# Five stacked graph layers on one core: ScalarE normalises the last two layers' results and copies the mask for every head and layer

**Profile.** How to read it: one execution, slowest core, us unless ns; L and a number is a source line. 1 busy time by engine, 2 the same in 40 slices (tenths; PEclk the granted TensorE clock), 3 DMA queues, 4 the chain that set the end, 5 groups by cost and what they waited for, 6 DMA issues and landing times.

```text
span 1454.5 us, 32128 instructions
## 1 busy us (share of the span) xinstructions
PE 1319.1 (91%) x11200; PEld 1230.4 (85%) x11200; DVE 1266.4 (87%) x3123; ACT 1074.6 (74%) x2657; POOL 966.9 (66%) x935
## 2 busy tenths in 40 slices
PE   7787999999999999999999999999999999999774
PEld 6676988988998898899898899889888989988663
DVE  6776899999999999999999999998999999899753
ACT  1477787887887787787778788777878878777621
POOL 1266667677777767676776767777676777777541
PEclk9798999999999999999999999999999999999986
DMA  6466375554747475575656546574646547565400
GB/s 192 116 125 134 81 142 102 125 121 98 158 98 138 101 134 118 109 144 108 144 96 136 115 107 127 110 153 95 142 98 124 120 102 158 96 124 100 83 3 27
DMA packets 339840, 167.42 MB, mean 115 GB/s; under 512 B 280672, under 2 KB 311008, under 8 KB 339680
## 3 DMA queue, kind: packets, MB, share of 16 engines
q1 hardware_dynamic: 339680, 165.37, 55.5%
HBM read 22.69 MB, written 8.39 MB: 21 GB/s over the span
## 4 chain that ended last, share of the span: by engine, by line
PE 61%; DVE 23%; ACT 8%; issue 5%; DMA 1%; SPq 1%; POOL 0%; DVEq 0%; POOLq 0%
PE bank L625 15%; PE bank L626 13%; PE bank L627 13%; DVE bank L1054 4%; PE bank L753 3%; DVE stats L1062 3%; PE bank L723 3%; PE bank L663 3%; PE bank L737 2%; DVE y L1079 2%; PE bank L708 2%; PE bank L769 2%; ACT prob L823 2%; DVE head_max L1086 2%; DVE neg_max L1016 2%
## 5 line engine op out<-in xcount | busy, mean ns | idle before, releaser
L850 ACT ACTIVATE p<-bank,head_max 128x256 f16<-128x256 f32 x512 | 214.3, 472 | 72.6 <-DVE head_max L1086 70.3
L1188 POOL TENSOR_TENSOR p<-xt,p 128x512 f16<-128x512 f32 x128 | 149.4, 1167 | 133.9 <-ACT xt L852 129.8
L1188 POOL TENSOR_TENSOR p<-prob,p 128x512 f16<-128x512 f32 x128 | 149.2, 1166 | 129.7 <-PE bank L770 91.9
L1194 POOL TENSOR_TENSOR rstd<-var_eps,half 128x2 f32<-128x2 f32 x160 | 113.6, 710 | 157.9 <-DVE var_eps L1073 149.6
L1153 POOL TENSOR_TENSOR xres<-xres,row_b 128x512 f32<-128x512 f32 x160 | 204.8, 1280 | 12.6
L1151 POOL TENSOR_TENSOR xres<-y,row_g 128x512 f32<-128x512 f32 x160 | 205.3, 1283 | 7.2 <-DVE y L1079 7.2
L1086 DVE TENSOR_REDUCE head_max<-bank 128x2 f32<-128x512 f32 x256 | 174.5, 682 | 33.1 <-PE bank L753 30.1
L625 PE MATMUL bank<-v,xt_hi 128*128 128x256 f32 x512 | 154.0, 301 | 16.7 <-DVE xt_lo L1030 16.1
L625 PE MATMUL bank<-xt_hi,wh_qk 128*128 128x256 f32 x512 | 155.5, 304 | 9.3 <-DVE xt_lo L974 5.9
L1079 DVE TENSOR_SCALAR y<-bank,mean_var,rstd 128x256 f32<-128x256 f32 x320 | 156.2, 529 | 6.1 <-POOL rstd L1194 5.9
L626 PE MATMUL bank<-g_hi,xt_hi 128*128 128x256 f32 x512 | 146.7, 286 | 0.0
(11 more groups left out here) (166 smaller groups left out, 4868.1 us busy)
## 6 DMA issues: line engine op xcount, KB each, us to landing
stack<-parts SPq DMA_DIRECT2D x512, 128.0 KB, 2.5
xin<-in_x SPq DMA_DIRECT2D x32, 256.0 KB, 3.1
adj_sb<-in_adj SPq DMA_DIRECT2D x32, 256.0 KB, 3.2
out<-xres SPq DMA_DIRECT2D x32, 256.0 KB, 2.4
p_t<-p SPq DMA_TRANSPOSE x256, 3.1
xt<-in_weights SPq DMA_DIRECT2D x8, 256.0 KB, 3.0
prob<-in_weights SPq DMA_DIRECT2D x7, 256.0 KB, 3.8
row_g<-in_rows SPq DMA_DIRECT2D x5, 128.0 KB, 3.0
```

The lines of the kernel that those rows point to most:

```text
L850: act.activation(p16[s][:, r % 2, c, 0, :], two(s, 0)[:, c, :], ACT.Exp, bias=head_max[s][:, r // 2, c, r % 2:r % 2 + 1])
L1188: pool.tensor_tensor(p16[s][:, r % 2, :, 1, :], p32[s][r % 2][:, :, :], p16[s][:, r % 2, :, 0, :], ALU.subtract).then_inc(head_lo[s], 1)
```

**Timings so far.**

- time, median of 3 runs (lowest to highest): 1459.77 us (1457.22 to 1462.36)
- the profiled execution: its own time, its span: 1456.36 us, 1454.5 us
- mean granted clock of TensorE: 0.976
- PE busy: 1319.1 us (91%)
- DVE busy: 1266.4 us (87%)
- ACT busy: 1074.6 us (74%)
- POOL busy: 966.9 us (66%)
- chain that ended last, by engine: PE 61%; DVE 23%; ACT 8%; issue 5%

**Task.**

```python
def _L0_gnn_ref(x, adj, Wq, Wk, Wv, Wo, bo, gamma, beta):      # layers 0 and 4
    Q = x @ Wq
    K = x @ Wk
    V = x @ Wv
    sc = jnp.einsum('bld,bmd->blm', Q, K) * scale
    mask = adj == 0
    sc = jnp.where(mask, -jnp.inf, sc)
...
    w = jax.nn.softmax(sc, axis=-1)
    out = jnp.einsum('blm,bmd->bld', w, V)
    y = x + out @ Wo + bo
    return layer_norm(y, gamma, beta)
...
x = _L0_gnn_ref(x, adj, ...)
x = _L1_gnn_ref(x, adj, ...)      # eight heads
x = _L2_gnn_ref(x, adj, ...)      # two layers: layers 2 and 3
x = _L3_gnn_ref(x, adj, ...)      # same form as layer 0, own weights
```

**Modification.** The mask matmuls on TensorE are gone: ScalarE copies the mask for layers 0 and 4 (`LAID`) and for head 0 (`lay -1`) as it did for the others. For layers 3 and 4 (`ACT_NORM`) VectorE makes one small value per row, shift = -mean * rstd, and ScalarE writes y = rstd * x + shift. The tables of all five engines are written anew; the repeated one of ScalarE is shown (y, o and z are the pairs of three ages), the others change in the same manner: the steps' places within the repeated part move, the set of steps of the other engines stays, but for steps that do nothing for a layer.

```diff
@@ -17,7 +17,8 @@
 EPS = 1e-5
 LO = 32
 FIRST = 1
-LAID = (2, 3)
+ACT_NORM = (3, 4)
+LAID = (0, 2, 3, 4)
 
 F32 = mybir.dt.float32
 F32R = mybir.dt.float32r
...
     "ACT": steps_of("""
-z0 score 4, z0 probs 4, o1 values 1, o0 probs 1, y0 turn 0, z1 turn 3, o1 head_exp 0, o1 lay 0, z1 project 3
-z1 relay 3, o1 head_exp 1, z1 values 3, o1 lay 1, y0 project 0, z1 score 3, y0 values 0, o0 turn 2, z1 probs 3
-o1 head_exp 2, o1 lay 2, y0 score 0, o1 head_exp 3, y0 probs 0, o1 lay 3, o0 project 2, o0 relay 2, o0 values 2
-o1 head_exp 4, z1 turn 4, o0 score 2, o1 lay 4, o0 probs 2, o1 head_exp 5, y0 turn 1, o1 lay 5, z1 project 4
-y0 project 1, o1 head_exp 6, o1 lay 6, z1 values 4, o0 turn 3, z1 score 4, y0 values 1, z1 probs 4
-o1 head_exp 7, o0 project 3, o0 relay 3, y0 head_exp 0, y1 turn 0, y0 lay 0, o0 values 3, o0 score 3
-y0 head_exp 1, o0 probs 3, y0 lay 1, y1 project 0, y0 head_exp 2, o1 probs 1, y0 lay 2, y1 values 0, y1 score 0
-y0 head_exp 3, o0 turn 4, y0 lay 3, y1 probs 0, y0 head_exp 4, y0 lay 4, o0 project 4, o1 turn 2, y0 head_exp 5
-y0 lay 5, o0 values 4, o1 project 2, o1 relay 2, y0 head_exp 6, o1 values 2, y1 turn 1, y0 lay 6, o1 score 2
-y0 head_exp 7, o1 probs 2, y1 project 1
+o1 turn 1, z1 score 2, z0 values 4, o0 head_exp 7, z1 probs 2, o1 project 1, z0 score 4, o1 lay -1, z0 probs 4
+o1 values 1, o0 probs 1, y0 turn 0, z1 turn 3, o1 head_exp 0, o1 lay 0, z1 project 3, z1 relay 3, z0 norm 4
+z1 values 3, o1 head_exp 1, y0 project 0, z1 score 3, o1 lay 1, y0 relay 0, z1 probs 3, y0 values 0, o0 turn 2
+o1 head_exp 2, y0 score 0, o1 lay 2, o0 project 2, y0 probs 0, o0 relay 2, o1 head_exp 3, o0 values 2, o1 lay 3
+z1 norm 3, o0 score 2, z1 turn 4, o1 head_exp 4, o0 probs 2, o1 lay 4, z1 project 4, o1 head_exp 5, o1 lay 5
+z1 relay 4, y0 turn 1, z1 values 4, o1 head_exp 6, z1 score 4, o1 lay 6, y0 project 1, z1 probs 4, o0 turn 3
+y0 lay -1, y0 values 1, o1 head_exp 7, o0 project 3, o0 relay 3, y1 turn 0, y0 head_exp 0, o0 values 3, y0 lay 0
+o0 score 3, z1 norm 4, o0 probs 3, y0 head_exp 1, y1 project 0, y0 lay 1, y1 relay 0, y1 values 0, y0 head_exp 2
+y0 lay 2, o1 probs 1, y1 score 0, y0 head_exp 3, o0 norm 3, y0 lay 3, y1 probs 0, o0 turn 4, y0 head_exp 4
+y0 lay 4, o1 turn 2, o0 project 4, y0 head_exp 5, y0 lay 5, o1 project 2, o0 relay 4, o1 relay 2, o1 values 2
+y0 head_exp 6, y0 lay 6
 """, AGES),
...
@@ -420,6 +425,7 @@
         mean_var = per_slot("mean_var", [C, 2])
         var_eps = per_slot("var_eps", [C])
         rstd = per_slot("rstd", [C])
+        shift = per_slot("shift", [C])
         wait_cell = per_slot("wait_cell", [1])
 
         beta_wide = sb("beta_wide", [2, C, LO + 1])
@@ -491,6 +497,11 @@
 
         def use(s, i):
             return i * 2 + s // PAIR
+
+        def factors(i, l):
+
+            each = [2 if k in ACT_NORM else 1 for k in range(LAYERS)]
+            return i * sum(each) + sum(each[:l]) + 1
 
         def inverses(i, l):
             return i * 6 + {0: 1, 2: 3, 3: 5, 4: 6}[l]
@@ -744,14 +755,11 @@
                 u, dst, q = use(s, i), two(s, 0), r // 2
                 if r % 2 == 0:
                     pe.wait_ge(stacked[s][q % 2], u * 128 + 64 * (q // 2) + 64)
-                if r == 0:
-                    pe.matmul(bank[s][0][:, :], identb[:, :], mask[s][:, :, :].rearrange("p c n -> p (c n)"), start=True, stop=False)
-                else:
-
-                    pe.wait_ge(mask_laid[s], u * (HEADS - 1) + r)
+
+                pe.wait_ge(mask_laid[s], u * HEADS + r + 1)
                 for c in range(C):
                     mm = pe.matmul(dst[:, c, :], stack[s][:, q % 2, 0, r % 2, c * P:(c + 1) * P],
-                                   stack[s][:, q % 2, 1, r % 2, :], start=False, stop=(c == C - 1), skip_group_check=(r > 0))
+                                   stack[s][:, q % 2, 1, r % 2, :], start=False, stop=(c == C - 1), skip_group_check=True)
                 mm.then_inc(head_scored[s], 1)
 
             def head_output(s, i, r):
@@ -838,6 +846,15 @@
                     act.wait_ge(mask_made[s], use(s, i) + 1)
                 act.activation(two(s, 1), mask[s][:, :, :], ACT.Copy).then_inc(laid[s], 1)
 
+            def norm(s, i, l):
+                if l not in ACT_NORM:
+                    return
+                act.wait_ge(rstd_made[s], factors(i, l) + 1)
+                for c in range(C):
+                    a = act.activation(y[s][:, c, :], two(s, 1)[:, c, :], ACT.Identity, bias=shift[s][:, c:c + 1],
+                                       scale=rstd[s][:, c:c + 1])
+                a.then_inc(normed[s], 1)
+
             def head_exp_of(s, i, r):
                 u = use(s, i)
                 act.wait_ge(head_maxed[s], u * HEADS + r + 1)
@@ -854,13 +871,16 @@
 
             def lay_mask(s, i, r):
 
-                act.wait_ge(head_exp[s], use(s, i) * HEADS + r + 1)
+                if r < 0:
+                    act.wait_ge(qk_lo_made[s], 2 * use(s, i) + 2)
+                else:
+                    act.wait_ge(head_exp[s], use(s, i) * HEADS + r + 1)
                 act.activation(two(s, 0), mask[s][:, :, :], ACT.Copy).then_inc(mask_laid[s], 1)
 
             for s in range(SLOTS):
                 act.sem_inc(pt_made[s], FIRST)
             all_turns(turns, {"turn": turn, "project": project, "values": values, "score": score, "probs": probs, "relay": relay,
-                                   "head_exp": head_exp_of, "lay": lay_mask},
+                                   "norm": norm, "head_exp": head_exp_of, "lay": lay_mask},
                       FIRST_ORDERS["ACT"], ORDERS["ACT"], LAST_ORDERS["ACT"])
 
 
@@ -1073,8 +1093,11 @@
                 dve.tensor_tensor(var_eps[s][:, :], mean_var[s][:, :, 1], eps[:, :], ALU.add).then_inc(mean_made[s], 1)
 
             def norm(s, i, l):
-                n = i * LAYERS + l + 1
-                dve.wait_ge(rstd_made[s], n)
+                dve.wait_ge(rstd_made[s], factors(i, l))
+                if l in ACT_NORM:
+                    dve.scalar_tensor_tensor(shift[s][:, :], mean_var[s][:, :, 0], -1.0, rstd[s][:, :],
+                                             ALU.mult, ALU.mult).then_inc(rstd_made[s], 1)
+                    return
                 for c in range(C):
                     a = dve.tensor_scalar(y[s][:, c, :], two(s, 1)[:, c, :], mean_var[s][:, c, 0:1], rstd[s][:, c:c + 1],
                                           ALU.subtract, ALU.mult)
```

More of the change, by code:

```diff
@@ L84 @@
[L84 to L88, removed]
@@ new lines @@
+a0 prep 10, a1 attend 0, a0 head_score 2, a0 head_output 0, a0 prep 11, a0 head_score 3, a0 prep 12
+a0 head_output 1, a0 head_score 4, a0 head_score 5, a0 head_output 2, a0 ready 0, a0 head_output 3, b0 turn 0
+b1 turn 0, a0 head_score 6, b0 project 0, a1 turn 1, a0 head_output 4, a0 head_score 7, b0 values 0
+a0 head_output 5, a1 project 1, b1 project 0, b0 score 0, a0 head_output 6, a0 head_output 7, a1 values 1
+a1 head_score 0, a0 probs 1, b0 probs 0, a0 attend 1, a1 head_score 1, b1 values 0, a1 head_score 2
@@ new lines @@
+a1 head_output 0, b1 score 0, a0 turn 2, a1 head_score 3, b0 attend 0, a1 head_output 1, a0 project 2
+a1 head_score 4, a0 values 2, a0 score 2, a1 head_output 2, a1 head_score 5, a0 probs 2, b0 turn 1
+a1 head_output 3, a0 attend 2, a1 head_score 6, b0 project 1, b0 values 1, a0 turn 3, a1 head_score 7
+a1 head_output 4, b1 probs 0, a1 head_output 5, a0 project 3, b0 head_score 0, a0 values 3, a0 score 3
+b0 head_score 1, a1 head_output 6, a1 head_output 7, a0 probs 3, b1 attend 0, b0 head_score 2, a0 attend 3
@@ L96 @@
+b0 head_output 0, a1 probs 1, b0 head_score 3, a1 attend 1, b0 head_output 1, a0 turn 4, b0 head_score 4
+a0 project 4, b0 head_output 2, b0 head_score 5, a1 turn 2, b0 head_output 3, a0 values 4, a1 project 2
+b0 head_score 6, a1 values 2, b0 head_output 4, a1 score 2, b1 turn 1, a0 score 4, b0 head_score 7
+b0 head_output 5, a1 probs 2, b1 project 1, a1 attend 2, a0 probs 4
 """, ENDS),
     "DVE": steps_of("""
-a0 mask 0, a0 prep 0, a0 turn 0, a1 mask 0, a0 prep 1, a1 turn 0, a0 project 0, a0 prep 2, a0 values 0
@@ L99 @@
[L99 to L108, removed]
@@ L119 @@
-a0 inverse 4, a0 attend 4, b1 values 1, b1 head_score 0, b1 head_output 0, a0 stats 4, a1 turn 3, a0 mean 4
+a0 mask 0, a0 prep 0, a0 turn 0, a1 mask 0, a0 prep 1, a1 turn 0, a0 project 0, a1 head_output 0, a0 prep 2
+a0 split 0, a0 score 0, a0 prep 3, a0 probs 0, a0 inverse 0, a1 project 0, a0 prep 4, a0 attend 0, a0 stats 0
+a0 mean 0, a1 score 0, a0 norm 0, a1 inverse 0, a0 prep 5, a0 turn 1, a0 prep 6, a0 project 1, a0 values 0
+a0 head_output 0, a1 values 0, a1 split 0, a0 prep 7, a0 head_score 0, a1 probs 0, a0 values 1, a0 prep 8
@@ new lines @@
+a0 head_score 1, a0 prep 9, a0 head_score 2, a0 prep 10, a0 head_score 3, a0 prep 11, a0 head_output 1
+a0 head_score 4, a0 prep 12, a0 head_score 5, a1 attend 0, a1 stats 0, a1 mean 0, b0 turn 0, a0 head_score 6
+a0 head_output 2, a0 project 2, a1 norm 0, a0 head_output 3, a0 head_score 7, a1 turn 1, a0 head_output 4
```

(107 more changed lines are left out.)

262 lines of the change are left out of this document (92 added, 170 removed).

**After the run.** Change in run time: +3.2%.

The changed kernel takes 1504.91 us in the median (1501.85 to 1508.29) against 1458.49 us before: the ratio is 1.0324, 95% interval 1.0295 to 1.0354, slower by about 46 us. The profiled execution of after has a span of 1504.8 us and a mean granted clock of 0.963 (0.976 before).

The account below looks back on a forecast made before the run. The prediction took TensorE, the fullest engine at 1046 of 1100 us, to bound the repeated middle. From 1460 us it took off 21 us of mask matmuls, other effects counted as equal: about 1438 us, range 1416 to 1462 us.

Parts of the forecast that it names:

- What TensorE no longer has to do: Repeated middle: 96 mask matmuls at an estimated 0.22 us of occupied pipeline each, 21 us in all, shorten the time.
- 64 small VectorE instructions of about 465 ns: Layers 3 and 4: VectorE takes these on, 30 us, and gives away 128 instructions of 528 ns, 68 us.
- VectorE's relief: VectorE has 38 us less work, falling from 92% to about 90% of the middle, which shortens some waits for it.
- ScalarE's load: 96 copies and 128 normalisations add 120 us, 80% to about 88% of the middle; waits lengthened equal those VectorE shortens.
- the rival named: ScalarE's steps delay TensorE: 31 us from normalisations, 20 us from copies, giving 1490 us; slower by over 0.3% had chance 0.13.
- The new order: The beginning and the end may lose or gain a few us by the rewritten order of steps.

**Why the prediction was wrong.**

It forecast 1438 us, a gain of 21 us; the kernel takes 1504.9 us, 46 us more than before. Two causes make up most of it: one step of the new order tables stands too late (18 us), and the small instruction by which VectorE makes the shift is held up by GpSimd (19 us). The gain that was to pay for the change, TensorE's mask matmuls, is worth 6 us and not 21. The steps in one order, each row a run:

| step, with the new tables | time | difference |
|---|---|---|
| kernel before (old tables, old work) | 1459.5 us | |
| new tables, old work | 1477.9 us | +18 |
| and masks written by ScalarE | 1481.1 us | +3 |
| and y of layers 3 and 4 by ScalarE, with the shift left out of the computation | 1485.4 us | +4 |
| and the shift by VectorE: the changed kernel | 1504.9 us | +19 |

The +3 and the +4 are within the intervals of their runs; the 18 and the 19 are clear of them.

1. **What TensorE no longer has to do was to shorten the time by all of its 21 us.** This step failed. TensorE was the fullest engine, 1046 of 1100 us, and a full engine was taken for the one that sets the pace. With the 96 mask matmuls simply left out of the kernel before, nobody doing their work, it took 1453.4 us: 6 us of the 21 came back, the rest turned into waiting. Leaving out one small VectorE instruction per layer, between statistics and y, gave 16 us (1442.3 us) of the 60 us that it kept VectorE busy. So neither engine's sum of work sets the pace alone. That the circle through the engines in their fixed orders does is the reading that fits all the runs; moving one step of it was worth 18 us (point 4). With the mask copies added on ScalarE nothing was left of the gain: the time rose by 3 us with the old normalisation (1477.9 to 1481.1), and by 11 us with the new one (1494.3 to 1504.9).

2. **The shift was priced at 64 small VectorE instructions of about 465 ns.** The term was mis-sized: they took 970 ns in the mean, 1119 in the median. The price was the mean of another small instruction's line, and that mean was itself a mixture (161 ns in the median, 1070 at the most). VectorE's relief by this exchange was 68 - 62 = 6 us, not 38. Another small instruction with two inputs, the addition of eps, grew from 60.5 to 71.0 us in all, and VectorE's busy time as a whole did not fall but rose by 21 us (1266.4 to 1287.2). The shift stands between rstd and y, and there it cost 19 us: both with it left out (1485.4 us) and with the same values made by two instructions with one tensor input each (1485.6 us). The reason is GpSimd: it starts its next long instruction as soon as rstd is made, and an instruction of VectorE with two inputs in SBUF ends only after GpSimd's does. The Trainium skill says so in "SBUF — State Buffer", section "Who interferes with whom": such an instruction contends with a GpSimd instruction that reads SBUF. Its section "SBUF: two separate sides" adds that whichever starts first has the shared ports for its whole instruction, while the other is blocked. The trace agrees: one shift ended at 606.40 us and GpSimd's instruction at 606.38; 55 of the 64 shifts ended 16 to 23 ns behind one of GpSimd's in this manner, and one where GpSimd was quiet took 0.15 us. The two instructions with one tensor input each were done in 0.34 us under a running GpSimd instruction of 1.17 us.

3. **VectorE's relief and ScalarE's load were taken to cancel.** There was no relief (point 2), and the load cost little only in part: without the shift, y on ScalarE costs 4 us against VectorE's own y (1485.4 and 1481.1 us, intervals that overlap), although ScalarE's busy time went from 903 to 940 of 1100 us; the mask copies ate the gain (point 1). So the rival named, ScalarE's steps in TensorE's way with 1490 us, had the right side and not the main mechanism. It is the mechanism in the old tables: with the new steps put into them by hand the kernel took 1692.9 us, TensorE waiting 36 us for y alone.

4. **The new order was to lose or gain a few us, and only at the beginning and the end.** This step failed too: in the middle the new tables were priced at nothing. With all work as before, the new tables took 1477.9 us. One place did it: the turn of layer 4 of one graph in each pair came late, TensorE stood up to 1.85 us for VectorE's half of it, once for each of the 13 pairs of the middle, and behind 11 of these waits it then ran at half clock for a stretch. With this turn back at its old place in three tables the kernel took 1460.3 us (ratio 1.0029, 0.9994 to 1.0064), and the clock never fell in the middle. How the 18 us divide between the wait and the clock isn't told apart: the share of the clock that was missing sums to 18.7 us, but the waits grew as well.

The parts aren't strictly additive: in the changed kernel itself the same wait, of 1.47 to 1.58 us, comes for all 13 pairs, but only four drops of the clock follow (6.9 us by the same sum, against 18.7). So the +18 of the tables and the +19 of the shift hold in this order of the rows; y and its shift together cost 24 us with the masks on ScalarE (1481.1 to 1504.9) and 16 us with them on TensorE (1477.9 to 1494.3). That the turn came late because y of layer 3 comes later from ScalarE is an argument, not shown. The turn's old place together with the new work, and with the shift of one input, wasn't tried.

**What to carry to other kernels.**

- Before work is taken off the fullest engine, leave it out: the run without it bounds the gain. In a kernel of fixed orders an engine at 95% gave back 6 of 21 us.
- The mean of one line is no price for a small instruction in another place. Look at its lowest and highest duration (160 and 1070 ns here) and at what GpSimd will run at that moment. Avoid two SBUF inputs on VectorE directly behind a GpSimd result: two `tensor_scalar` with the second value as the per-row scalar took 0.34 us together, and the one instruction with two inputs 970 ns.
- With new order tables, run the old work in them first, and look for the longest single wait of TensorE and the clock behind it; one step moved by a few places was worth 18 us.

**What the runs showed of the hardware that was not expected.**

- 64 VectorE instructions of 128x2 with two inputs in SBUF took 151 ns at the least and 1119 ns in the median; the 55 long ones all ended 16 to 23 ns after an instruction of GpSimd. The two-input addition of eps, 378 ns in the mean before, has the same pattern (0.47 and 0.16 us in the run with only the new tables, at 648.08 and 652.68).
- TensorE's granted clock fell to 0.51 (1.2 of 2.4 GHz) behind a stand of 1.85 us, in a middle that otherwise kept 1.00. The length of one stand doesn't decide it alone: with only the new tables two stands of 1.85 us were not followed by a drop and one of 1.47 us was, and with the turn put back a stand of 1.65 us (for a DMA) was not. In the kernel before, whose longest waits there are 1.4 us, it never fell between 200 and 1300 us.
- ScalarE's 128x256 instruction takes 480 ns with a per-row bias and 567 ns with per-row bias and scale. The Trainium skill, "ScalarE: Activation LUTs", section "What ACT_TABLE_LOAD costs", gives about 93 ns for each operand that is such a per-row pointer; the 87 ns here are near it.
